# A four-block gated cross-attention stack on one Trainium2 core: loading, four attentions and three feed-forwards re-ordered

## The chip, the cores and the metric

The program runs on one core of one Trainium2 chip. The core has five engines that run their own instruction streams: TensorE (PE in the profile; its weight loads are PEld), VectorE (DVE), ScalarE (ACT), GpSimd (POOL) and SyncE (SP), which here only starts transfers. The metric is the time of one execution on the device in microseconds (us), the median of three runs.

## The reference

`x` is `[8, 128, 128]` (8 batches of 128 tokens of 128 features), the context `ctx` is `[8, 77, 128]`, all float32. Four blocks run in a row, each an attention over the context and a feed-forward, each with a layer norm before it and a gated addition behind it:

```python
x = x + tanh(g_xattn[l]) * attention_l(layernorm(x), ctx)
x = x + tanh(g_ffn[l])   * feedforward_l(layernorm(x))      # l = 0, 1, 2, 3

# attention 0
q = ctx @ W.T + b;  a = softmax(x @ q.T);  relu((a @ ctx) @ W.T + b)
# feed-forward 0: one scale for the whole tensor, codes of 8 bits
scale = sigmoid(clip) * max(abs(x)) / 127;  xq = clip(round(x / scale)) * scale
h = silu(xq @ Wg.T) * (xq @ Wu.T);  fake_quant(h) @ Wd.T
# attention 1: 8 heads of 16;  feed-forward 1: ternary weights, one scale per token
# attention 2 (x is the first operand, ctx the second, per batch)
sim = (x @ w1)[:, None] + (ctx @ w2)[None] + (x * w3) @ ctx.T + b
hq = softmax(sim) @ ctx;  hc = softmax(max(sim, axis=ctx)) @ x
concat(x, hq, x * hq, x * hc) @ W_qv + b
# feed-forward 2: FP4, one scale per block of 16 features
scale = max(max(abs(block)) / 6, 1e-12);  q = nearest(block / scale) * scale
h = silu(fp4(x) @ fp4(Wg).T) * (fp4(x) @ fp4(Wu).T);  fp4(h) @ fp4(Wd).T
# attention 3: 16 heads of 8
# feed-forward 3: one scale for the whole tensor, codes of 16 bits
out = quant16(gelu(quant16(x) @ W_in + b_in)) @ W_out + b_out
```

## The kernel before

The whole program is one function with a block for each engine, written out by hand; every engine runs its instructions in the order of the text and waits on named semaphores. No scheduler moves anything. Everything lives in SBUF: `X` holds the stream with the tokens on the 128 partitions and (batch, feature) along the free axis; `C` is the context. Work is done in two halves `g` of four batches each, so that one half's step on an engine stands beside the other half's on another.

**Engines in a layer.** VectorE takes statistics (`bn_stats`, `bn_aggr`), GpSimd makes the inverse root `rstd` from the variance (lines 545 and 547), VectorE makes `Z`, the normalised stream (line 973), TensorE transposes it (line 1519) and ScalarE copies the transpose out of PSUM into `ZT` (`evac`, line 662). VectorE adds the layer's output to `X` (for instance line 1404).

**Start.** SyncE issues the loads in one order: both halves of `x`, the context `C`, the weight `W0` with its bias as a column and as a row, then the other weights. GpSimd makes the constants, takes the first `rstd`, and clears the padded buffers `SP`, `VC1` and `VC3` (lines 558 to 563). TensorE begins with 7 fillers. A filler (`keep_busy`, line 1499) is a product of 512 columns into an unused PSUM bank, whose result nobody reads:

```python
def keep_busy(n, bank_):
    for _ in range(n):
        mm(bank_[:, :], identb[:, :], identb[:, :].unsqueeze(1).to_broadcast([P, 4, P]),
           start=True, stop=True)
```

The first attention then makes the context's product `TQT` (line 1514), the scores (1529), the values `U0` (1535, with a product of a row of ones and the bias behind each, 1536), transposes the probabilities (1541) and makes the output (1550). VectorE makes the softmax in between and, beside it, quantises weights.

**Codes of feed-forward 0 and 3.** The scale needs the maximum over all partitions: VectorE reduces along the free axis, TensorE transposes the column to one row, VectorE reduces it to one number, and TensorE multiplies it by a row of ones to put it on all partitions (`global_max`, two trips). Then VectorE multiplies `Z`, rounds it by adding and subtracting 12582912.0, TensorE transposes the codes, and VectorE takes them out of PSUM. The inner activations are coded likewise for half of the tokens at a time.

**Head attentions (`attention()`, lines 1655 to 1755).** Queries of one quadrant of heads are multiplied by block-diagonal keys `KB1` and `KB3` (built by GpSimd, line 552, `block_keys`), so that scores of all heads lie in one row; the work runs in units, 4 of two batches for 8 heads, 8 of one batch for 16 heads. For each unit TensorE makes scores (line 1682), VectorE maximum and difference, ScalarE the exponential into `SP`, TensorE transposes it in 10 pieces (1695), ScalarE and VectorE copy them out, TensorE multiplies by the placed values `VC` (1712). The units overlap: scores of unit k+1 stand ahead of the transposes of unit k.

**Third attention (lines 1830 to 1874).** Scores of the halves (1837: the row of context terms; 1840), softmax over the context, and beside it the second softmax over tokens (`mxc`, `bt`, lines 1846 and 1849) whose column `ba` is multiplied into `Z` by eight products of one column (1854). From these VectorE makes the weights `WAD`, one for each batch. Attended context `HQ` (1861), then for each batch three products into one PSUM place: `ZT` by `WAD` (1870), `HQT` by `WQV` (1871), `ZHT` (their elementwise product) by `WQV` (1872).

**Third feed-forward (lines 1363 to 1435).** `fp4_numbers` takes block maxima, scale, inverse and the scaled numbers on VectorE; `fp4_round` rounds them in two operations; GpSimd multiplies the rounded numbers by the scale (637); TensorE transposes the result, multiplies by the weights; VectorE multiplies the two inner products (1393). The inner product is quantised in four quarters (`n` from 2 to 5).

**Last feed-forward (lines 1925 to 1956).** As above, GELU on ScalarE, and the result scaled, added to `XB` (X plus bias, GpSimd line 653) and stored in two halves.

## Time and profile before

| | us |
|---|---|
| three runs | 323.42, 325.5, 329.43 (median 325.5) |
| the profiled execution | 325.33 |
| its span | 323.5 |
| PE busy | 249.4 (77%), 1406 instructions |
| PEld busy | 173.9 (54%) |
| DVE busy | 212.9 (66%), 535 instructions |
| ACT busy | 121.8 (38%), 212 instructions |
| POOL busy | 71.4 (22%), 89 instructions |

The span is the time from the first to the last instruction of the profiled execution; 1.8 us of the execution lie around it. Busy times add up instructions of an engine; matmuls are pipelined, and their ends are modelled. The mean granted clock of TensorE over the span is 0.858, where 1 is full speed. The eight layers take these stretches of the span: first attention with loading 0 to 36.5, first feed-forward to 73.2, first head attention to 115.6, second feed-forward to 144.6, third attention to 176.5, third feed-forward to 226.9, last head attention to 289.6, last feed-forward to 323.5.

### The profile page before, as it was taken

How to read it: one execution, taken by the hardware profiler on the slowest of the kernel's cores; microseconds unless marked ns; L12 is line 12 of the kernel's file. 1: busy time of each engine (PE TensorE's matmuls, PEld its weight loads, DVE VectorE, ACT ScalarE, POOL GpSimd, SP SyncE). 2: the span in 40 equal slices, each digit the busy share in tenths (PEclk: the TensorE clock that was granted, in tenths of full speed). 3: DMA queues.
4: the chain of work that ended last, by engine and by line, in shares of the span. 5: the costliest groups of instructions: out<-in, count | busy, mean ns of one | idle time of the engine just before them, and what ended most of it. 6: DMA issues, size and time to landing. Idle time of an engine off the chain costs nothing.

```text
span 323.5 us, 3931 instructions
## 1 busy us (share of the span) xinstructions
PE 249.4 (77%) x1406; PEld 173.9 (54%) x1408; DVE 212.9 (66%) x535; ACT 121.8 (38%) x212; POOL 71.4 (22%) x89
## 2 busy tenths in 40 slices
PE   5699964577499866678799298668499999876985
PEld 2466640363398631444488167355268878744355
DVE  7992778896756567875545938996464478266561
ACT  1312765316834344551120143334333354510720
POOL 4700340367693110014001210233000001030000
PEclk9999996559959997799959789799655699996999
DMA  6651012002220000000000000000000000000002
GB/s 179 156 156 35 0 17 25 0 2 15 12 16 5 2 0 0 0 2 1 0 2 0 0 0 2 0 0 1 0 2 1 2 0 2 0 0 0 2 0 66
DMA packets 25834, 5.70 MB, mean 18 GB/s; under 512 B 17772, under 2 KB 25558, under 8 KB 25814
## 3 DMA queue, kind: packets, MB, share of 16 engines
q1 hardware_dynamic: 25814, 5.45, 8.6%
q8 instruction: 11, 0.18, 0.2%
q14 instruction: 9, 0.07, 0.1%
HBM read 4.23 MB, written 0.52 MB: 15 GB/s over the span
## 4 chain that ended last, share of the span: by engine, by line
PE 52%; DVE 35%; ACT 4%; issue 3%; POOL 3%; DMA 1%; DVEq 0%; ACTq 0%; POOLq 0%
PE OB L1712 10%; DVE Z L973 6%; PE TB L1695 4%; PE SB L1682 4%; PE SB L1499 3%; PE SB L1942 3%; PE OB L1953 2%; POOL rstd L547 2%; PE TB L1519 2%; DVE mxu L1168 2%; DVE SP L1174 2%; PE OB L1499 2%; DVE HQ L1385 2%; PE OB L1536 2%; ACT HQ L662 2%
## 5 line engine op out<-in xcount | busy, mean ns | idle before, releaser
L545 POOL TENSOR_SCALAR veps<-meanvar 128x4 f32<-128x4 f32 x16 | 4.1, 253 | 163.1 <-DVE meanvar L958 163.1
L1499 PE MATMUL SB<-identb 128*128 128x512 bf16 x122 | 33.9, 410 | 3.8 <-DVE H L1393 2.7
L1712 PEld LDWEIGHTS OB<-VC,HQ 128*128 128x128 f32 x240 | 33.8, 226 | 2.3 <-issue 2.2
L1712 PE MATMUL OB<-VC,HQ 128*128 128x27 f32 (+2 forms) x240 | 33.8, 299 | 0.8 <-ACT HQ L662 0.8
L1168 DVE TENSOR_REDUCE mxu<-SB 128x8 f32<-128x616 f32 x24 | 18.1, 794 | 23.7 <-PE SB L1682 23.7
L662 ACT ACTIVATE HQ<-TB 128x512 f32<-128x512 f32 (+1 forms) x36 | 18.0, 525 | 36.3 <-PE TB L1695 35.5
L973 DVE TENSOR_SCALAR Z<-X,meanvar,rstd 128x128 f32<-128x128 f32 x64 | 25.5, 555 | 8.4 <-POOL rstd L547 8.4
L1695 PE MATMUL TB<-ident,SP 128*128 128x128 f32 x120 | 21.7, 326 | 2.7 <-ACT HQ L662 2.7
L1695 PEld LDWEIGHTS TB<-ident,SP 128*128 128x128 f32 x120 | 16.8, 171 | 6.6 <-issue 5.6
L1499 PEld LDWEIGHTS SB<-identb 128*128 128x128 bf16 x122 | 12.1, 104 | 14.9 <-DVE H L1393 2.8
L1682 PE MATMUL SB<-KB,TMP 32*128 32x154 f32 (+1 forms) x128 | 13.0, 506 | 8.4 <-DVE SP L1174 8.4
L1174 DVE TENSOR_TENSOR SP<-SB,mxu 128x616 f32<-128x616 f32 x24 | 17.9, 788 | 0.0
L953 DVE TENSOR_REDUCE hm<-H 128x1 f32<-128x512 f32 (+1 forms) x22 | 14.9, 682 | 3.8 <-ACT H L919 3.6
L804 ACT ACTIVATE SP<-SP 128x616 f32<-128x616 f32 x24 | 16.1, 710 | 3.2 <-DVE SP L1174 3.1
L547 POOL TENSOR_TENSOR rstd<-veps,minus_half 128x4 f32<-128x4 f32 x16 | 16.6, 1038 | 1.3
L1499 PE MATMUL OB<-identb 128*128 128x512 bf16 x47 | 14.5, 468 | 2.1 <-POOL identb L539 2.1
L1151 DVE RECIPROCAL rcu<-OB 128x16 f32<-128x16 f32 x12 | 3.0, 252 | 17.2 <-PE OB L1712 17.2
L552 POOL TENSOR_TENSOR KB<-A,hmask 128x154 f32<-128x154 f32 (+1 forms) x16 | 9.9, 653 | 19.5 <-ACT A L662 17.7
L1682 PEld LDWEIGHTS SB<-KB,TMP 32*128 32x128 f32 x128 | 6.4, 239 | 13.2 <-issue 13.2
L662 ACT ACTIVATE ZT<-TB 128x512 f32<-128x512 f32 x10 | 6.0, 596 | 16.0 <-PE TB L1519 16.0
L919 ACT ACTIVATE H<-SB,bin,gs 128x512 f32<-128x512 f32 x8 | 6.2, 777 | 14.2 <-PE SB L1942 13.7
L967 DVE BATCH_NORM_STATS2 stats<-X 128x6 f32<-128x128 f32 x48 | 10.4, 280 | 1.1 <-DMA X<-in_x 0.8
(327 smaller groups left out, 536.1 us busy)
## 6 DMA issues: line engine op xcount, KB each, us to landing
X<-in_x SPq DMA_DIRECT2D x2, 256.0 KB, 3.2
out<-TMP SPq DMA_DIRECT2D x2, 256.0 KB, 2.3
C<-in_ctx SPq DMA_DIRECT2D x1, 308.0 KB
WF<-in_L_ffn_w_gate SPq DMA_DIRECT2D x2, 128.0 KB, 3.2
WF<-in_L_ffn_w_up SPq DMA_DIRECT2D x2, 128.0 KB, 3.1
WF<-in_L_ffn_w_gate SPq DMA_DIRECT2D x1, 256.0 KB, 2.9
WF<-in_L_ffn_w_up SPq DMA_DIRECT2D x1, 256.0 KB, 3.3
WF<-in_L_ffn_w_down SPq DMA_DIRECT2D x1, 256.0 KB, 4.0
```

Source lines behind the costliest of these rows:

```text
L547: v.tensor_tensor(rstd[:, b], veps[:, b], minus_half[:, b], ALU.pow).then_inc(s_rstd, 1)
L662: act(dst, src, ACT.Copy).then_inc(name, 1)
L804: act(part, part, ACT.Exp).then_inc(s_a_exp, 1)
L953: return v.tensor_reduce(dst, src, axis, ALU.max, apply_absolute_value=True)
L967: step(v.bn_stats(stats[:, b, :], X[:, b, :]))
L973: ts(Z[:, b, :], X[:, b, :], meanvar[:, b, 0:1], rstd[:, b:b + 1], ALU.subtract, ALU.mult).then_inc(s_z_ready, 1)
L1168: step(v.tensor_reduce(most(i), hd.piece_of_scores(SB4, i), AX.X, ALU.max))
L1174: tt(SP[:, u % 2, at:at + PIECE].rearrange("p (j h s) -> p j h s", j=rows, s=S), hd.piece_of_scores(SB4, i), most(i).unsqueeze(3).to_broad ...
L1499: mm(bank_[:, :], identb[:, :], identb[:, :].unsqueeze(1).to_broadcast([P, 4, P]), start=True, stop=True)
L1682: last = mm(SBK[j][:, i * hd.cols:(i + 1) * hd.cols], QT[q, b, :], kb[q, b, :, :].rearrange("p h s -> p (h s)"), start=True, stop=True)
L1695: last = tr(TB[(3 * n + t) % 2][:, (k - k0) * P:(k - k0 + 1) * P], SP[:, u % 2, k * P:(k + 1) * P], ident[:, :])
L1712: last = mm(OB[0][:, at:at + k], PTT[:, u % 2, i * hd.ch + c, :], vc[:, u * hd.ub + i, c, 0:k], start=(c == 0), stop=(c == hd.ch - 1), ski ...
```

## The change

Parts of every engine's program are written in another order, and some are replaced. The arithmetic of the reference stays, except that where the order of two multiplications is free it is used.

**Loading and first attention.** The second half of `x` is loaded behind `C` and `W0`, and the bias gets a semaphore of its own. GpSimd clears only the padding of `SP`, ahead of the first statistics; ScalarE clears `VC1` and `VC3`.
```diff
+            load_x(0)
...
             load(C[:, :, :], ctx_in.rearrange("b s d -> s b d"), s_ld_ctx)
             load(W0[:, :], a0_w, s_ld_a0)
-            load(b0col[:, :], a0_b.rearrange("(p a) -> p a", a=1), s_ld_a0)
-            load(b0row[:, :], a0_b.rearrange("(a p) -> a p", a=1), s_ld_a0)
+            load_x(1)
+            load(b0col[:, :], a0_b.rearrange("(p a) -> p a", a=1), s_ld_b0)
+            load(b0row[:, :], a0_b.rearrange("(a p) -> a p", a=1), s_ld_b0)
...
+            v.memset(WD2T[:, 2, :], 0.0).then_inc(s_pads, 1)
+            v.memset(SP[:, :, :].rearrange("p u (b k) -> p (u b) k", b=2)[:, :, H1.width:H1.pad], 0.0).then_inc(s_pads, 1)
+            v.memset(V1[:, :, :, H1.e:H1.e + 1], 1.0).then_inc(s_v_ones, 1)
+            v.memset(V3[:, :, :, H3.e:H3.e + 1], 1.0).then_inc(s_v_ones, 1)
             rsqrt(0, 0)
             rsqrt(0, 1)
-            v.memset(WD2T[:, 2, :], 0.0).then_inc(s_pads, 1)
-            v.memset(SP[:, :, :], 0.0).then_inc(s_pads, 1)
-            v.memset(VC1[:, :, :, :], 0.0).then_inc(s_v_zero, 1)
-            v.memset(VC3[:, :, :, :], 0.0).then_inc(s_v_zero, 1)
-            v.memset(V1[:, :, :, H1.e:H1.e + 1], 1.0).then_inc(s_v_ones, 1)
-            v.memset(V3[:, :, :, H3.e:H3.e + 1], 1.0).then_inc(s_v_ones, 1)
...
+            for vc in (VC1, VC3):
+                flat = vc[:, :, :, :].rearrange("p b c k -> p (b c k)")
+                evac(flat, zero[:, 0:1].to_broadcast(list(flat.shape)), s_v_zero)
```
Ahead of the piece, GpSimd makes the constants; the piece itself is GpSimd's program from the cast of the identity on. Before:
```order
L539 CAST identb<-ident 128x128
L545 TENSOR_SCALAR veps<-meanvar 128x4
L547 TENSOR_TENSOR rstd<-veps,minus_half 128x4
L545 TENSOR_SCALAR veps<-meanvar 128x4
L547 TENSOR_TENSOR rstd<-veps,minus_half 128x4
L558 MEMSET WD2T 128x128
L559 MEMSET SP 128x2560
L560 MEMSET VC 128x2040
L561 MEMSET VC 128x2160
L562 MEMSET V 77x64
L563 MEMSET V 77x128
```
After:
```order
L549 CAST identb<-ident 128x128
L566 MEMSET WD2T 128x128
L567 MEMSET SP 128x4x24
L568 MEMSET V 77x64
L569 MEMSET V 77x128
L555 TENSOR_SCALAR veps<-meanvar 128x4
L557 TENSOR_TENSOR rstd<-veps,minus_half 128x4
```
The memsets stand ahead of the statistics' inverse roots, the two of `VC` have left the engine, and `SP`'s is 4 by 24 elements instead of 2560.

TensorE begins with 9 fillers, transposes the first half of `Z` ahead of the context's product, makes the first half's scores ahead of the second half's transposes, and writes the bias of `U0` by one product of 512 columns for each half. VectorE's statistics go by halves, and the softmax is interleaved with the weights' quantisation.
```diff
+            scores0(0)
+            transpose_z(0, 1, 2 * HB, banks=OB)
+            scores0(1)
+
+            eng.wait_ge(s_ld_b0, 32)
+            for g in range(2):
+                mm(OB[g][0:S, :], ones[0:1, 0:S], b0row[:, :].unsqueeze(1).to_broadcast([1, HB, P]),
+                   start=True, stop=False)
                 for i, b in halves(g):
-                    o = OB[g][0:S, i * P:(i + 1) * P]
-                    mm(o, CT[:, b, :], W0T[:, :], start=True, stop=False)
-                    last = mm(o, ones[0:1, 0:S], b0row[:, :], start=False, stop=True)
+                    last = mm(OB[g][0:S, i * P:(i + 1) * P], CT[:, b, :], W0T[:, :], start=False, stop=(i == HB - 1))
                 last.then_inc(s_u0_psum, 1)
```
**First and last feed-forward.** `global_max` is one product of the maxima, broadcast along the free axis, by the identity; each partition then holds all 128 of them and reduces its own row. `Z` is transposed and copied out before its scale is known (`z_transposed_for_codes`), and scaled and rounded there. The inner activations are coded chunk by chunk (six in the first, eight in the last), and TensorE multiplies each chunk as it comes. The weight maxima `w2a` stand between the two halves' normalising of the first feed-forward, the product `R2T` behind its second maximum, a table load for SiLU ahead of the first attention's last step on ScalarE. `XB` waits for the last `Z`. The output leaves in three pieces, of 4, 2 and 2 batches.
```diff
+            def global_max(k):
+                eng.wait_ge(s_g_pm, k + 1)
+                mm((SBK[1] if k == 0 else OB[0])[:, 0:P], pm[:, 0:1].to_broadcast([P, P]), ident[:, :],
+                   start=True, stop=True).then_inc(s_g_rows, 1)
...
-            def global_max(k):
-                eng.wait_ge(s_g_pm, k + 1)
-                tr(OB[0][0:1, 0:P], pm[:, 0:1], ident[:, :]).then_inc(s_g_row, 1)
-                eng.wait_ge(s_g_max, k + 1)
-                mm(OB[0][:, P:P + 1], ones[0:1, :], gm[0:1, k:k + 1], start=True, stop=True).then_inc(s_g_bc, 1)
...
+            done = scaled(0)
+            for n in range(6):
+                after = scaled(n + 1) if n < 5 else None
+                rounded(n, done)
+                done = after
...
             eng.wait_ge(s_x_ready, XR[7])
+            eng.wait_ge(s_z_ready, 16 * HB)
             eng.wait_ge(s_tbo, 1)
             v.tensor_tensor(XB[:, :, :], X[:, :, :],
                             tbo[:, :].unsqueeze(1).to_broadcast([P, B, P]), ALU.add).then_inc(s_xb, 1)
...
+            for c in range(4):
+                eng.wait_ge(s_f3_code, c + 1)
+                if c == 0:
+                    eng.wait_ge(s_f3_qi, 1)
+                for i in range(HB):
+                    last = mm(OB[0][:, i * P:(i + 1) * P], HQ[:, c * HT + i * P:c * HT + (i + 1) * P],
+                              WOUTd[:, c, :], start=(c == 0 and i == 0), stop=(c == 3), skip_group_check=True)
```
**Block-diagonal keys.** GpSimd builds the last attention's keys (`KB3`) no longer behind those of the first head attention but behind the second feed-forward's codes of weights and its second inner product (`s_h_ready` 8: six of the first feed-forward, two of the second):
```diff
             eng.wait_ge(s_hmasks, 2)
+            eng.wait_ge(s_zct0, 2)
             block_keys(H1, KT1, KB1, hmask1, s_kb1, 2)
-            block_keys(H3, KT3, KB3, hmask3, s_kb3, 4)
...
-            eng.wait_ge(s_wf1_round, 1)
+            eng.wait_ge(s_wf1_code, 1)
             v.memset(H2P[0][:, :, I0:384], 0.0).then_inc(s_pads, 1)
+            eng.wait_ge(s_h_ready, 8)
+            block_keys(H3, KT3, KB3, hmask3, s_kb3, 4)
             rsqrt(4, 0)
```
**Third attention.** The probabilities of the first half are transposed and multiplied ahead of the column `ba`; `z_times_hq` and `added_weights` alternate on VectorE; the output goes operand by operand over four batches.
```diff
-            eng.wait_ge(s_wad, B)
-            for g in range(2):
+                    mm(y(i), HQT[:, b, :], WQV[:, 1, :], start=(i == 0), stop=False, skip_group_check=True)
                 eng.wait_ge(s_zht, g + 1)
                 for i, b in halves(g):
-                    o = SBK[g][:, i * P:(i + 1) * P]
-                    mm(o, ZT[:, b, :], WAD[:, b, :], start=True, stop=False)
-                    mm(o, HQT[:, b, :], WQV[:, 1, :], start=False, stop=False)
-                    last = mm(o, ZHT[:, b, :], WQV[:, 2, :], start=False, stop=True)
+                    mm(y(i), ZHT[:, b, :], WQV[:, 2, :], start=False, stop=False, skip_group_check=True)
+                eng.wait_ge(s_wad, HB * (g + 1))
+                for i, b in halves(g):
+                    last = mm(y(i), ZT[:, b, :], WAD[:, b, :], start=False, stop=True, skip_group_check=True)
```
TensorE's program from the transposed maxima `mxc` to the end of the first half's output, before (`SB` is a PSUM bank, `TB` another, the products of `identb` are fillers):
```order
L1846 MATMUL TB<-ident,mxc 8x128
L1499 MATMUL SB<-identb 128x512 x6
L1849 MATMUL TB<-ident,bt 128x8
L1499 MATMUL SB<-identb 128x512
L1541 MATMUL SB<-ident,SG 77x128 x4
L1854 MATMUL TB<-ba,Z 128x1 x8
L1499 MATMUL SB<-identb 128x512 x4
L1541 MATMUL SB<-ident,SG 77x128 x4
L1861 MATMUL OB<-HQ,C 128x128 x8
L1499 MATMUL SB<-identb 128x512 x2
L1870 MATMUL SB<-A,ZT 128x128
L1871 MATMUL SB<-WQV,A 128x128
```
After:
```order
L2004 MATMUL TB<-ident,mxc 8x128
L1647 MATMUL SB<-identb 128x512 x7
L1693 MATMUL SB<-ident,SG 77x128 x4
L1647 MATMUL SB<-identb 128x512 x2
L2009 MATMUL TB<-ident,bt 128x8
L2014 MATMUL OB<-HQ,C 128x128 x4
L1693 MATMUL SB<-ident,SG 77x128 x4
L2021 MATMUL TB<-ba,Z 128x1 x8
L2014 MATMUL OB<-HQ,C 128x128 x4
L2030 MATMUL SB<-WQV,A 128x128 x4
L2033 MATMUL SB<-WQV,A 128x128 x4
L2036 MATMUL SB<-A,ZT 128x128 x4
```
The one-column products have moved behind the first half's attended context and the second half's transposes, and the products by `WAD` (L2036, L1870 before) behind the other two operands'.

**Third feed-forward.** For the stream, block maxima are taken of `mean - x`, which ScalarE makes (`less_mean`), and `rstd` is multiplied into the scale afterwards (`fp4_spread`, `fp4_z_scale`; GpSimd's `rsqrt_and_guard` makes the bound for tiny blocks); the sign comes back with the -1.0 of `inner2`. VectorE multiplies the first half's rounded numbers by the scale itself. `added5(0)`, the first half's addition to `X`, stands ahead of the last rounding. TensorE has 26 fillers where it had 12 and 13.
```diff
+            added4(0)
+            stats_of(5, 0, XR[4] + 1)
+            added4(1)
+            top_a = fp4_top(0)
+            eng.wait_ge(s_x_ready, XR[4] + 2)
+            token_stats(5, 4)
+            token_stats(5, 5)
+            spread_a = fp4_spread(0, top_a)
+            token_stats(5, 6)
+            inverse_a = fp4_inverse(0, spread_a)
+            token_stats(5, 7)
+            fp4_numbers(0, inverse_a)
+            mean_and_variance(1)
+            fp4_z_scale(0)
+            fp4_round(0, HB * P // 16)
+            eng.wait_ge(s_f4_r, 1)
+            tt(half(ZQ, 0).rearrange("p b (k s) -> p (b k) s", s=16),
+               F4N[:, 0:HB * P].rearrange("p (k s) -> p k s", s=16),
+               f4s[:, 0:HB * P // 16].unsqueeze(2).to_broadcast([P, HB * P // 16, 16]), ALU.mult).then_inc(s_f4_done, 1)
...
+            added5(0)
+            fp4_round(5, NB4)
+            eng.wait_ge(s_f4_r, 6)
```
**Head attentions.** 23 fillers are put into each:
```diff
                 scores(0)
+                keep_busy(10, OB[1])
                 for k in range(hd.units + 2):
                     if k + 1 < hd.units:
                         scores(k + 1)
+                    if k == 0:
+                        keep_busy(5, OB[1])
...
                         transpose_probabilities(k)
+                    if k < 2:
+                        keep_busy(4, OB[1])
```
TensorE's program of the last head attention from the first scores on, before:
```order
L1682 MATMUL SB<-KB,TMP 128x308 x8
L1695 MATMUL TB<-ident,SP 128x128 x10
L1682 MATMUL SB<-KB,TMP 128x308 x4
L1712 MATMUL OB<-VC,HQ 128x27 x9
L1712 MATMUL OB<-VC,HQ 128x18
```
After:
```order
L1833 MATMUL SB<-KB,TMP 128x308 x4
L1647 MATMUL OB<-identb 128x512 x10
L1833 MATMUL SB<-KB,TMP 128x308 x4
L1647 MATMUL OB<-identb 128x512 x5
L1846 MATMUL TB<-ident,SP 128x128 x10
L1647 MATMUL OB<-identb 128x512 x4
L1833 MATMUL SB<-KB,TMP 128x308 x4
```
The fillers stand behind the first scores, behind the second, and behind the transposes of the first two units.

## Rows read from the trace of the kernel before

**Rows 1.** The page's chain that ended last: shares of the span by engine.
```profile
PE 52%; DVE 35%; ACT 4%; issue 3%; POOL 3%; DMA 1%; DVEq 0%; ACTq 0%; POOLq 0%
```
**Rows 2.** Windows by stage: stretch, length, busy time and instructions of each engine, clock, DMA.
```profile
core 0: us, PE busy (x) PEld busy (x) DVE busy (x) ACT busy (x) POOL busy (x), PEclk, DMA share, GB/s
0.00:36.50 36.50, 29.61 (x106) 19.67 (x107) 25.80 (x70) 10.23 (x21) 10.56 (x22) 1.00 0.44 117
...
73.20:115.60 42.40, 34.29 (x262) 26.80 (x263) 25.33 (x65) 23.02 (x40) 24.98 (x21) 0.92 0.16 10
...
144.60:176.50 31.90, 27.93 (x154) 20.52 (x153) 16.09 (x57) 4.78 (x10) 5.08 (x6) 0.84 0.00 1
176.50:226.90 50.40, 35.54 (x195) 25.18 (x193) 39.03 (x94) 16.67 (x28) 10.96 (x13) 0.90 0.00 0
226.90:289.60 62.70, 55.22 (x355) 42.18 (x355) 34.35 (x79) 26.07 (x51) 2.57 (x5) 0.78 0.00 1
```
**Rows 3.** Timeline of TensorE, first attention: start, duration, engine, line, operation, out<-in, count.
```profile
19.07 0.63 PE L1535 MATMUL OB<-W0T,CT 128*77 128x128 f32 x2
...
28.55 0.70 PE L1536 MATMUL OB<-b0row,ones 1*77 1x128 f32 x2
...
31.09 3.75 PE L1550 MATMUL OB<-SG,HQ 77*128 77x128 f32 x16
```
**Rows 4.** Windows of 4 us in the third attention, columns as in rows 2.
```profile
160.00:164.00 4.00, 4.00 (x20) 3.17 (x21) 1.24 (x6) 0.07 (x1) 0.00 (x0) 0.62 0.00 0
...
172.00:176.00 4.00, 4.00 (x36) 3.75 (x35) 2.23 (x10) 0.00 (x0) 0.60 (x2) 1.00 0.00 0
```
**Rows 5.** Timeline of VectorE and GpSimd at the start (in brackets: idle before, releaser).
```profile
6.54 1.11 DVE L973 TENSOR_SCALAR Z<-X,meanvar,rstd 128x128 f32<-128x128 f32 x4 [0.31 <-POOL rstd L547]
...
7.88 6.90 DVE L973 TENSOR_SCALAR Z<-X,meanvar,rstd 128x128 f32<-128x128 f32 x4 [0.23 <-POOL rstd L547]
...
11.85 1.90 POOL L561 MEMSET VC<- 128x2160 f32 x1
```
**Rows 6.** Timeline of GpSimd in the first feed-forward: the last attention's keys.
```profile
62.05 6.66 POOL L552 TENSOR_TENSOR KB<-A,hmask 128x308 f32<-128x308 f32 x8 [17.74 <-ACT A L662]
```
**Rows 7.** Timeline of GpSimd and VectorE in the third feed-forward.
```profile
183.41 1.06 POOL L637 TENSOR_TENSOR ZQ<-HQ,f4m 128x512 f32<-128x512 f32 x1 [4.13 <-DVE HQ L1385]
183.96 0.54 DVE L1369 TENSOR_SCALAR f4s<-f4a 128x32 f32<-128x32 f32 x1
```
**Rows 8.** Timeline, end of the third attention and third feed-forward.
```profile
175.77 0.75 DVE L1404 SCALAR_TENSOR_TENSOR X<-SB,tg,X 128x512 f32<-128x512 f32 x1 [0.54 <-PE SB L1872]
...
184.52 1.11 PE L1519 MATMUL TB<-ident,ZQ 128*128 128x128 f32 x4 [6.20 <-POOL ZQ L637]
...
213.98 0.88 DVE L1383 SCALAR_TENSOR_TENSOR HC<-HQ 128x704 f32<-128x704 f32 x1
```
**Rows 9.** Timeline of TensorE: a run of fillers, then scores of the last attention.
```profile
185.43 4.36 PE L1499 MATMUL OB<-identb 128*128 128x512 bf16 x13
...
246.79 1.41 PE L1682 MATMUL SB<-KB,TMP 32*128 32x308 f32 x8
...
255.52 1.26 PE L1682 MATMUL SB<-KB,TMP 32*128 32x308 f32 x8
...
261.06 0.80 PE L1682 MATMUL SB<-KB,TMP 32*128 32x308 f32 x8
...
266.13 0.80 PE L1682 MATMUL SB<-KB,TMP 32*128 32x308 f32 x8
```
**Rows 10.** Timeline of the last feed-forward: GpSimd, VectorE, TensorE.
```profile
289.53 2.34 POOL L653 TENSOR_TENSOR A<-X,tbo 128x1024 f32<-128x1024 f32 x1
289.59 3.13 DVE L973 TENSOR_SCALAR Z<-X,meanvar,rstd 128x128 f32<-128x128 f32 x4 [1.47 <-POOL rstd L547]
...
298.37 8.36 PE L1942 MATMUL SB<-ZT,WINT 128*128 128x512 f32 x16
...
312.66 7.38 PE L1953 MATMUL OB<-WOUTd,HQ 128*128 128x128 f32 x64 [0.43 <-DVE HQ L1476]
```

595 lines of the change are left out of this document (350 added, 245 removed).

## Prediction

> **What bounds the kernel now.** I read four views in this order: busy time and granted clock by stage, the chain that ended last, the timeline of each stage, and the waits. The chain runs through TensorE for half of the span and through VectorE for a third [rows 1], and changes hands at almost every step: eight layers in a row, each needing the whole of the one before. So no engine's total is the bound, and I price each stage by what ends last in it. The stage table [rows 2] gives the lengths of those that change most: 36.5 us for loading and first attention, 42.4 for the first head attention, 31.9 and 50.4 for the third attention and feed-forward, 62.7 for the last head attention. Its clock column matters as much as its busy columns: in the last head attention the mean is 0.78, and since the two levels are 1.0 (2.4 GHz) and 0.5 (1.2 GHz), 0.44 of 62.7 us, some 27 us, ran at the lower one. In the first head attention (0.92) it is about 7 us.
>
> The column is not to be believed in the first 36 us. It says 1.00 there, but sixteen f32 passes take 3.75 us, 0.234 each [rows 3], where 36 passes of the same kind fill 4.00 us, 0.111 each, in a stretch that is at the full level [rows 4]. The start runs at the lower level throughout.
>
> **Loading and first attention, by 5.4.** VectorE normalises the first four tokens' Z in 1.11 us and the second four in 6.90, because GpSimd's memsets run beside them until 13.75 [rows 5]. The change gives the two large ones (VC) to ScalarE, which waits for data then anyway, cuts SP's to its padding, and puts all of it ahead of the first statistics. The two ScalarE writes are some 4 us from 2.1 on by my estimate and end before the context is transposed, so I cost them at nothing; uncovered they would cost up to 4. X's second half is now loaded behind C and W0, and its statistics come after the first Z: 7.65 + 1.3 for statistics + 1.35 for the inverse root + 1.1 puts the second Z at 11.45, not 14.78. Scores of the first half go ahead of the second half's transposes, and the last scores end at 16.8, 2.3 earlier. Then the sixteen alternating products of U0 (the first starts at 19.07, the last at 28.55, [rows 3]: 0.63 apart, 10.1 us) become eight at 0.46 (two passes of 0.234) and two biases of 512 columns at about 1.7: 7.1. Gain 2.3 + 3.0, with the outputs' shorter wait 5.4. The bound below: 2 us, if the late X or C holds the chain.
>
> **First feed-forward, by 3.3.** The global maximum needs one TensorE round trip instead of two (by my estimate 0.45 each time), but the first is paid back by the weight maxima now put in front of it. The rounding goes in six pieces through VectorE, ScalarE and TensorE, and the block-diagonal keys of the last attention, 6.66 us of GpSimd beside it [rows 6], leave this stage. By steps VectorE's last statistics come 3.0 us sooner, of which ScalarE's copies and table load ahead of the next stage leave 1.8 to 3.9; I take 2.8.
>
> **Second feed-forward, slower by 2.8.** Those 6.66 us land here, at the second product H. A tiny VectorE operation that should take under 0.2 took 0.54 and ended at 184.50, when GpSimd's operation ended at 184.47 [rows 7]: it stood still for it. Eight small scale operations stand in the 6.7 us; each meets one of eight GpSimd operations of 0.83 and waits some 0.35 on average. VectorE is the bound there, nothing hides it. Bounds 0 and 6.
>
> The Trainium skill (SBUF — State Buffer, section SBUF: two separate sides) says that VectorE and GpSimd hold the shared port pair for a whole instruction, and that a VectorE operation with two SBUF inputs is locked out by a GpSimd one that reads SBUF. The rows agree [rows 5, 7]. By the page the loss is what I took; if small operations slipped through, the sum would be 4.3 better (2.8 here, 1.5 in the last stage).
>
> **Third attention, by 7.8.** Bias rows and shorter fillers bring the second scores 1.25 forward. The first half's probabilities are now transposed and multiplied before the eight one-column products, and the output products are ordered by operand, so that only the last four of a half wait for the added weights. At 0.111 a pass [rows 4] the output (48 passes) takes 5.3 and starts at 162.4; the second X update comes at 167.9 instead of 175.77 [rows 8]. This holds only if the clock does: before, it fell as the one-column products began (0.62 in the four microseconds around them, [rows 4]), and the mean of 0.84 [rows 2] makes it some 10 us at the lower level. Now denser work stands in front of them, so I take the full level; at 0.22 a pass from there on the gain is 1.3, and that is the other bound.
>
> **Third feed-forward, by 6.4.** Before, the codes of the first half wait for statistics, inverse root and normalising; the transposes of them start 8.75 after the second X update (175.77 to 184.52, [rows 8]). Now the block maxima are taken of x minus mean (ScalarE), and the scale is spread and multiplied afterwards: update 0.75, maximum 0.69, the four interleaved statistics 0.9, spread and inverse 0.5, product 0.7, aggregation 0.4, ScalarE 0.7, two roundings 1.4, product 0.7 put it at 6.5. The second half's codes and the first inner products then overlap, and VectorE is full from 10.6 after the update to the fourth rounding: 4.1 for eight inner products, 9.7 for four maxima, inverses and scalings, 5.3 for three roundings of two 0.88 operations [rows 8], 1.2 idle, 20.3. So that rounding ends 30.9 after the update; before, what follows it started at 213.98, 38.2 after: 7.3 gained. The tail gives 0.9 back: the first half's X update now stands ahead of the fifth rounding and waits 2.5 for GpSimd, a transpose and a product.
>
> **Head attentions, by 1.5 and 6.0.** 23 fillers go into each. Thirteen such fillers took 4.36 [rows 9], 0.335 on average; with the levels a factor of two apart I take it that about half ran at 0.43 and the rest at 0.215, that is, that a run of them raises the clock. In the last attention unit three to unit four took 8.73, units five to six 5.07 [rows 9]; with the clock up from the first unit, 7.0 come back over units two to five. The ten behind the first scores lie beside some 3 us of VectorE's maxima and differences; at the low level they take 4.3, so about 1.0 is paid. In the first attention 3.2 is to be had, and 1.7 goes to the 13 fillers that stand in TensorE's own queue.
>
> **Last feed-forward, by 5.9.** GpSimd's X plus bias starts beside the last Z and makes it 3.13 instead of 1.1 [rows 10]; now it waits for Z. It then stands beside the combination of the two maxima (two SBUF inputs), which by the lock above waits until 293.1. Z is transposed before its scale is known, so no transposes follow it: the big products start at 295.85, not 298.37 [rows 10], and at the full level, where the first used to be at the lower: 3.75 by the last GELU. The single round trip gives 0.25, codes by chunk and the last 256 columns' shorter tail 1.9: the 64 passes of 7.38 [rows 10] now begin after one chunk.
>
> **Sum.** 5.4 + 3.3 + 1.5 - 2.8 + 7.8 + 6.4 + 6.0 + 5.9 = 33.5. The profiled execution took 325.33 (span 323.5), the median of the three runs is 325.5, so the sum needs no correction: 325.3 - 33.5 = 291.8, say 292.
>
> **Rivals.**
> - *The clock falls in the third attention all the same.* For it: the one-column products are still there. Against: more work on either side of them. Its output then takes twice as long and the 26 fillers behind it are in the way at first: 6.5 + 1.5 lost, 300.
> - *The clock rises in the first microseconds.* Nine fillers now reach to the context's arrival, where seven left a gap. For it: thirteen raised it later [rows 9]. Against: f32 passes at 0.234 kept TensorE busy from 16 to 34 us without raising it [rows 3]. The U0 products, probabilities and outputs would take half, until ScalarE's table load is in the way: 5.6 more, 286. The Trainium skill (TensorE: Matmul & The Clock Gate, section What's actually happening) has activity release the throttle, which by itself would speak for this case.
> - *The fillers don't raise it in the last attention.* Then 6.0 is not gained and 23 of 0.43, less 3 of cover, cost 6.6: 304.6.
> - *Slower: the clock goes down and stays down in both head attentions,* because the fillers delay the transposes more than they fill. Price: (8.73 - 5.07) for five more units of the last and three of the first, 29.3, plus 13 uncovered fillers at 0.43 in each, 11.2, and the 7.5 not gained: 48, against 33.5: 340. It decides as soon as the loss passes 33.5, that is with four or five of those eight units at the low level. Against: the first of the two runs all but 7 us at the full level now.
>
> **How the numbers follow.** The forecast, 292, gets 0.50 (its own range 286 to 298, from the bounds of the second feed-forward and the start); the third attention at the low level 0.22; the early clock 0.15; fillers without effect 0.09; slower 0.04. The range from 284 to 303 holds all but the last two cases' upper parts and some below 284. A measurement of this kernel, whose three runs lay 1.8% apart, tells about 2% from no change, here 6.5 us: faster 0.94, same 0.02, slower 0.04.
>
> **What would show it.** Right: the second half of the first Z takes 1.1 and the first X is complete near 31; second X update of the third attention 22 to 24 us after its first Z (31 before); the last attention's scores 5.1 apart from the third unit on; its clock above 0.9; large products of the last stage 6 us after the last Z statistics. Wrong: small VectorE operations of the second feed-forward that take no longer than before, a clock near 0.5 in the output products of the third attention, or a last attention that still shows 8.7 us between scores. If the total is above 306, the fillers have cost what they were to bring.

## The result and the profile after

Four executions of the changed kernel took 287.43, 290.79, 291.05 and 292.95 us, median 290.92; the kernel before, four times beside it, 324.46. The ratio is 0.894, with a 95% interval from 0.883 to 0.906: faster, by some 33 us. 292 had been forecast, with a range of 284 to 303.

The profile is that of the execution of 292.95 us, the slowest of the four (span 291.2). The same kernel was profiled once more later (289.20, span 287.4); where a stage differs, the second stands beside the first.

To compare stages, I cut both spans where the last update of X ends in each layer (in the last layer, at the end of the span), and take the mean granted clock of each stretch. The gain "forecast" is the term of the sum.

| stage | before | after | again | gain (after, again) | forecast |
|---|---|---|---|---|---|
| loading, first attention | 36.51 | 27.11 | 29.22 | 9.4, 7.3 | 5.4 |
| first feed-forward | 35.43 | 32.41 | 29.81 | 3.0, 5.6 | 3.3 |
| first head attention | 41.24 | 41.53 | 40.74 | -0.3, 0.5 | 1.5 |
| second feed-forward | 33.57 | 33.71 | 32.41 | -0.1, 1.2 | -2.8 |
| third attention | 29.77 | 24.69 | 23.06 | 5.1, 6.7 | 7.8 |
| third feed-forward | 46.49 | 40.34 | 41.26 | 6.2, 5.2 | 6.4 |
| last head attention | 64.36 | 61.23 | 60.79 | 3.1, 3.6 | 6.0 |
| last feed-forward | 36.13 | 30.18 | 30.11 | 6.0, 6.0 | 5.9 |
| sum | 323.5 | 291.2 | 287.4 | 32.3, 36.1 | 33.5 |

So the total came out as forecast, but not by its terms: the start and the second feed-forward gave more, the third attention and the two head attentions less.

The column of the kernel before is one execution. Two more profiles of that kernel, each with one edit at its very start (both stand under the experiments), run the same instructions from the first feed-forward on. In them the first head attention took 45.60 and 46.50, the second feed-forward 32.18 and 32.19, the last head attention 64.36 and 62.46, and the last feed-forward 34.94 and 34.68. So the gain of a single stage is uncertain by 1 to 5 us, and in the first head attention even its sign depends on the profile that one compares with.

These are the windows of the profile after, cut in this way; the columns are those of [rows 2].

```profile
0.00:27.11 27.11, 20.89 (x100) 13.27 (x100) 16.47 (x64) 16.14 (x29) 5.03 (x22) 0.87 0.60 156
27.11:59.52 32.41, 24.43 (x108) 14.78 (x108) 28.85 (x77) 18.55 (x34) 7.55 (x14) 0.69 0.12 12
59.52:101.05 41.53, 36.69 (x287) 27.03 (x286) 25.65 (x66) 21.33 (x36) 23.79 (x19) 0.95 0.16 10
101.05:134.76 33.71, 23.48 (x128) 12.15 (x126) 26.10 (x85) 17.02 (x28) 8.02 (x13) 0.85 0.00 1
134.76:159.45 24.69, 22.07 (x137) 17.87 (x136) 13.50 (x51) 6.95 (x15) 5.12 (x6) 0.86 0.00 1
159.45:199.79 40.34, 31.50 (x186) 23.92 (x185) 32.84 (x72) 15.26 (x29) 12.34 (x14) 0.96 0.00 1
199.79:261.02 61.23, 54.92 (x377) 41.34 (x376) 35.93 (x85) 27.10 (x53) 2.53 (x4) 0.89 0.00 1
261.02:291.20 30.18, 23.71 (x124) 14.39 (x122) 19.07 (x48) 9.97 (x14) 3.61 (x3) 1.00 0.06 18
```

The clock column says where to look. The last feed-forward is at 1.00 and comes out as forecast. The third attention is at 0.86, though full clock was forecast; the last head attention has 0.89 where 0.79 stood before in the same cut.

**The start.** VectorE's timeline answers to [rows 5], TensorE's to [rows 3]:

```profile
6.47 1.11 DVE L1018 TENSOR_SCALAR Z<-X,meanvar,rstd 128x128 f32<-128x128 f32 x4 [1.48 <-POOL rstd L557]
...
10.26 1.12 DVE L1018 TENSOR_SCALAR Z<-X,meanvar,rstd 128x128 f32<-128x128 f32 x4 [0.64 <-POOL rstd L557]
...
26.39 0.72 DVE L1108 SCALAR_TENSOR_TENSOR X<-TMP,tg,X 128x512 f32<-128x512 f32 x1
```
```profile
2.19 3.64 PE L1647 MATMUL OB<-identb 128*128 128x512 bf16 x9 [2.19 <-POOL identb L549]
5.70 0.75 PE L1655 MATMUL TB<-ident,C 77*128 77x77 f32 x8
...
8.13 1.20 PE L1677 MATMUL SB<-CT,W0T 128*128 128x308 f32 x4
...
13.89 1.08 PE L1685 MATMUL OB<-b0row,ones 1*77 1x512 f32 x2
14.89 1.40 PE L1688 MATMUL OB<-W0T,CT 128*77 128x128 f32 x8
16.22 1.99 PE L1685 MATMUL OB<-b0row,ones 1*77 1x512 f32 x2
18.14 1.99 PE L1688 MATMUL OB<-W0T,CT 128*77 128x128 f32 x8
...
21.75 2.32 PE L1702 MATMUL OB<-SG,HQ 77*128 77x128 f32 x16
```
The context's transposes in the kernel before, which waited for its load:
```profile
7.09 1.29 PE L1507 MATMUL TB<-ident,C 77*128 77x77 f32 x8 [1.80 <-DMA C<-in_ctx]
```

The second half of Z takes 1.12 instead of 6.90, as forecast. What was not: the first product of the bias takes 1.08 and the second, the same instruction, 1.99. TensorE ran at the higher level from about 6 to 15 us, and again from about 23 on (the sixteen output passes take 2.32, where they took 3.75 before), and I had taken the lower one for the whole start. In the repeat the level fell at about 13, both products of the bias took 1.99, and the stage ended 2.1 later.

**The third attention.** TensorE behind the one-column products (L2021):

```profile
147.21 2.06 PE L2021 MATMUL TB<-ba,Z 128*128 128x1 f32 x16
149.13 2.05 PE L2014 MATMUL OB<-HQ,C 77*128 77x128 f32 x8
150.98 1.91 PE L2030 MATMUL SB<-WQV,A 128*128 128x128 f32 x8
152.68 1.92 PE L2033 MATMUL SB<-WQV,A 128*128 128x128 f32 x8
154.39 1.59 PE L2036 MATMUL SB<-A,ZT 128*128 128x128 f32 x8
155.82 1.06 PE L2030 MATMUL SB<-WQV,A 128*128 128x128 f32 x8
```

Eight passes take 1.06 at full level and 1.9 here; the clock fell again at the place where it fell before [rows 4], but was back after some seven microseconds (in the repeat after some three and a half). Against 1.06 each, the four long rows lost 3.2 (0.99 + 0.85 + 0.86 + 0.53).

**The last head attention.** Scores and, at the end, the products with the values:

```profile
214.57 0.80 PE L1833 MATMUL SB<-KB,TMP 32*128 32x308 f32 x8
220.17 0.80 PE L1833 MATMUL SB<-KB,TMP 32*128 32x308 f32 x8
225.25 0.80 PE L1833 MATMUL SB<-KB,TMP 32*128 32x308 f32 x8
...
241.35 2.31 PE L1863 MATMUL OB<-VC,HQ 128*128 128x27 f32 x20
...
246.16 3.06 PE L1863 MATMUL OB<-VC,HQ 128*128 128x27 f32 x20 [0.46 <-ACT HQ L684]
...
253.41 4.29 PE L1863 MATMUL OB<-VC,HQ 128*128 128x27 f32 x20
```

Units three to four lie 5.60 apart instead of 8.73 [rows 9], then 5.08: the middle is at full level, as forecast. But the same twenty products take 2.31 at 241, 3.06 at 246 and 4.29 at 253. The clock now falls in the last two units, which it had not done in the profile of the kernel before, and part of the gain goes back there. It had done so in another profile of that kernel, the one with nine fillers at the start below: there the last twenty products took 4.29, at a granted clock of 0.50 from 277 to 290.

### The profile page after: what moved, and what is told of

It reads as the page before. It is cut to its first block and busy times, and to the rows that moved or that the text cites. A ratio compares the mean times of both kernels' runs of the same rounds, so it can differ in the third digit from the quotient of the medians.

```text
span 291.2 us, 4024 instructions
## 1 busy us (share of the span) xinstructions
PE 237.7 (82%) x1433; PEld 164.8 (57%) x1433; DVE 198.4 (68%) x541; ACT 132.3 (45%) x234; POOL 68.0 (23%) x92
## 5 line engine op out<-in xcount | busy, mean ns | idle before, releaser
L1647 PE MATMUL SB<-identb 128*128 128x512 bf16 x114 | 31.6, 411 | 0.9 <-ACT H L964 0.9
L1863 PEld LDWEIGHTS OB<-VC,HQ 128*128 128x128 f32 x240 | 30.8, 209 | 1.9 <-issue 1.9
L1863 PE MATMUL OB<-VC,HQ 128*128 128x27 f32 (+2 forms) x240 | 30.7, 283 | 0.7 <-ACT HQ L684 0.7
L1647 PE MATMUL OB<-identb 128*128 128x512 bf16 x96 | 24.9, 407 | 2.2 <-POOL identb L549 2.2
L1846 PE MATMUL TB<-ident,SP 128*128 128x128 f32 x120 | 19.5, 301 | 3.4 <-ACT HQ L684 3.4
L1018 DVE TENSOR_SCALAR Z<-X,meanvar,rstd 128x128 f32<-128x128 f32 x56 | 15.6, 343 | 8.5 <-POOL rstd L557 8.5
L1846 PEld LDWEIGHTS TB<-ident,SP 128*128 128x128 f32 x120 | 15.2, 157 | 6.5 <-issue 6.1
L1647 PEld LDWEIGHTS OB<-identb 128*128 128x128 bf16 x96 | 9.4, 104 | 13.3 <-issue 3.4
L1833 PE MATMUL SB<-KB,TMP 32*128 32x154 f32 (+1 forms) x128 | 9.6, 392 | 1.8 <-DVE SP L1234 1.8
L1663 PE MATMUL TB<-ident,Z 128*128 128x128 f32 x40 | 6.7, 294 | 3.9 <-DVE Z L1018 3.8
```

The costliest lines, as they stand in the source:

```text
L1018: ts(Z[:, b, :], X[:, b, :], meanvar[:, b, 0:1], rstd[:, b:b + 1], ALU.subtract, ALU.mult).then_inc(s_z_ready, 1)
L1833: last = mm(SBK[j][:, i * hd.cols:(i + 1) * hd.cols], QT[q, b, :], kb[q, b, :, :].rearrange("p h s -> p (h s)"), start=True, stop=True)
L1846: last = tr(TB[(3 * n + t) % 2][:, (k - k0) * P:(k - k0 + 1) * P], SP[:, u % 2, k * P:(k + 1) * P], ident[:, :])
L1863: last = mm(OB[0][:, at:at + k], PTT[:, u % 2, i * hd.ch + c, :], vc[:, u * hd.ub + i, c, 0:k], start=(c == 0), stop=(c == hd.ch - 1), ski ...
```

## The experiments

All times are medians of as many executions as are named, with the kernel before run beside them on the same chip (its median lay between 324.8 and 327.0). The stages are cut as above, in one profile each.

**Seven fillers at the start.**
```diff
-            keep_busy(9, OB[0])
+            keep_busy(7, OB[0])
```


> The changed kernel with 7 fillers at the start instead of 9. Nothing else differs. Theory A (the two fillers, which close the gap to the context's arrival, raise the clock at the start): the transposes of the context and the products of the start go back to the lower level, 0.234 a pass, and the second half of the first X update ends near 31 instead of 27.1, where the forecast had put it: about 4 us slower, 295. Theory B (the denser order of the real products raises it, whatever the fillers do): the update still ends within 0.5 of 27.1, and the time stays within 1 us of 290.9.

Measured: 289.57 (287.29 to 292.15, 4 runs); the update ends at 29.02. That is 1.9 later than in the first profile of the changed kernel, but kernels with all nine fillers ended it at 28.55, 29.05, 29.22 and 29.85 too. The context's product takes 1.20, as with nine. Only the eight transposes ahead of it are still at the lower level:

```profile
5.30 1.28 PE L1655 MATMUL TB<-ident,C 77*128 77x77 f32 x8
```

They take 1.28 here, and 0.70 to 1.17 in the ten profiles with nine fillers. So the two fillers are not what raised the clock, though it may rise a little sooner with them; my rival's reason was wrong, though its clock came.

**The order of the loads alone, and the two fillers alone, in the kernel before.**
In the first, x's second half is taken from ahead of C; in the second, `keep_busy(7, ...)` becomes `keep_busy(9, ...)`.
```diff
             load(W0[:, :], a0_w, s_ld_a0)
+            load_x(1)
```


> The kernel before with one edit: the second half of x is loaded behind C and W0. Theory A (it is the gap in front of the context, 5.29 to 7.09, that holds the clock down at the start, and the order of the loads closes it): the context's transposes start before 6, its product takes 1.20 instead of 2.42, and half of the first stage or more runs at the higher level. Theory B (the rest of the changed order is needed for the clock): the product takes 2.42 although the context is there, and the first stage ends within 1.5 us of 36.5.

> The kernel before with one edit: 9 fillers at the start instead of 7, which leaves 0.9 of the gap of 1.8 us ahead of the context's transposes. Theory A (any work in the gap raises the clock): the context's product takes 1.20 instead of 2.42. Theory B (only a gap closed altogether does, or other work): it takes 2.42 again and the first stage ends near 36.5.

Measured: 328.41 and 326.32, one execution each, beside 327.03 for the kernel before. TensorE with the loads in the new order, then with nine fillers in the old order:

```profile
2.12 3.00 PE L1502 MATMUL OB<-identb 128*128 128x512 bf16 x7 [2.12 <-POOL identb L542]
5.68 0.75 PE L1510 MATMUL TB<-ident,C 77*128 77x77 f32 x8 [0.56 <-DMA C<-in_ctx]
...
7.33 1.30 PE L1517 MATMUL SB<-CT,W0T 128*128 128x308 f32 x4 [0.37 <-ACT W0T L665]
8.72 0.66 PE L1522 MATMUL TB<-ident,Z 128*128 128x128 f32 x4
16.10 1.11 PE L1522 MATMUL TB<-ident,Z 128*128 128x128 f32 x4 [6.72 <-DVE Z L976]
```
```profile
2.12 4.02 PE L1499 MATMUL OB<-identb 128*128 128x512 bf16 x9 [2.12 <-POOL identb L539]
7.28 1.29 PE L1507 MATMUL TB<-ident,C 77*128 77x77 f32 x8 [1.14 <-DMA C<-in_ctx]
...
9.25 2.42 PE L1514 MATMUL SB<-CT,W0T 128*128 128x308 f32 x4 [0.47 <-ACT W0T L662]
```

With the context there at 5.68 TensorE waits 0.56 behind the fillers, and the next products run at the higher level; with a wait of 1.14 they do not. The load order alone brings the early clock. Each of these is one profile; but the context's product takes 1.20 in all eleven profiles of the changed kernel and its versions, and 2.42 in both with the old order. With nine fillers in the old order the first stage took 35.74, so theory B of that run holds. In the kernel with the new load order alone the early clock is lost again: the second half of Z is held up by GpSimd's memsets, TensorE waits 6.72 us for it, and then runs at 1.11 for four transposes instead of 0.66. Its first stage took 37.78, longer than before. So theory A's mechanism holds and its price does not: the loads bring the clock, and other edits must keep work there to use it. That these are the moved memsets and the order by halves is read from the two timelines; no run tests it by itself.

**No fillers in the head attentions.** The 10, 5 and 4 + 4 fillers of `attention()` left out in both.
```diff
                 scores(0)
-                keep_busy(10, OB[1])
```


> The changed kernel without the 23 fillers in each of the two head attentions. Theory A (the forecast: they give 1.5 and 6.0): 7.5 us slower, 298, with a granted clock near 0.78 in the last head attention. Theory B (the trace after: the units in the middle gained 6.8, but the clock fell in the last two units, at 247 to 261, and took 4 back): without the fillers that late fall does not come, and the loss is what the two stages gained by their marks, 2.8 us, 294. Theory C (a low stretch only changes its place): within 1 us of 290.9.

Measured: 297.36 (296.45 to 303.99, 4 runs), 6.4 more than 290.92: theory A's size. The last head attention took 70.64 at a granted clock of 0.69, against 61.2 at 0.89. The first took 37.71, 3 to 4 less than with fillers. Theory B's late fall came all the same: the clock was at 0.5 from 253 to 264 in this kernel, without any fillers. That fall is not the fillers' doing.

**Fillers in the last attention only.** In the first, the three lines are under `if l == 6`.

> The changed kernel with the 23 fillers in the last head attention only, none in the first. Theory A (by the marks of the run without any: the first head attention took 37.7 there and 40.7 to 41.5 with them, the last 70.6 and 61.2 to 62.3): the first attention's fillers cost 3.0, so this is 3 us faster than the changed kernel, 287 to 288. Theory B (the fillers of the first also keep the clock up in what follows, or its shorter time was that run's clock alone): the second feed-forward or the last attention gets longer by as much, and the time stays within 1 us of 290.

Measured: 294.54 (290.08 to 296.64, 4 runs), beside 327.03 for the kernel before. The ratio is 0.896 (interval 0.885 to 0.907), against 0.894 for the changed kernel: not told apart from it, and not the 3 us faster of theory A. This is what one profile hid. Here the windows of the first head attention, without fillers, in the profile of this kernel and in that of the kernel without any:

```profile
58.39:101.45 43.06, 36.27 (x249) 28.82 (x250) 25.73 (x65) 20.54 (x35) 23.74 (x19) 0.80 0.16 9
```
```profile
60.17:97.88 37.71, 30.35 (x250) 23.38 (x250) 25.57 (x65) 20.33 (x35) 23.74 (x19) 0.95 0.18 11
```

The same instructions take 37.7 or 43.1, as the clock falls in the middle of the stage briefly or for long (a mean of 0.95 or 0.80). A forecast of 3 us from the marks of a single profile was taken from a lucky one. The seven profiles with all 23 fillers lie between, 39.61 to 41.53: against the lucky one the fillers cost some 3 us, against the other they save some 2.

**The 64-column products.**
```diff
-                last = mm(TB[0][:, b:b + 1], Z[:, b, :], ba[:, b:b + 1], start=True, stop=True)
+                last = mm(TB[0][:, 64 * b:64 * (b + 1)], Z[:, b, :], ba[:, b:b + 1].to_broadcast([P, 64]), ...)
...
-            step(v.tensor_copy(hcT[:, :], TB[0][:, 0:B]))
+            step(v.tensor_copy(hcT[:, :], cols(TB[0], 64, B)[:, :, 0]))
```


> The changed kernel with the third attention's eight one-column products made 64 columns wide (the column repeated; only the first of the 64 is read). Theory A (the clock falls because of these one-column products): it stays at 1.0 from 148 to 156, the products behind them take 1.06 for eight passes instead of 1.9 to 2.05, and the stage takes 21.5 instead of 24.7: 3.2 us faster, 287.7. Theory B (the fall has another cause, before them or outside of this stage): the products behind them still take 1.9 or more, and the time stays within 1 us of 290.9.

Measured: 285.30 (285.10 to 287.75, 5 runs), 5.6 less than the changed kernel, and 4.3 less than the version with seven fillers at the start (289.57), which ran on the same chip. TensorE at the same place:

```profile
145.26 1.90 PE L2021 MATMUL TB<-ba,Z 128*128 128x64 f32 x16
146.99 1.11 PE L2014 MATMUL OB<-HQ,C 77*128 77x128 f32 x8
147.94 1.06 PE L2030 MATMUL SB<-WQV,A 128*128 128x128 f32 x8
```

The sixteen passes take no longer 64 columns wide (1.90) than one column wide (2.06; 1.84 in the repeat), and what follows runs at full level. The stage took 21.44 or 21.45 in this and in the four other profiles with this edit, and 23.06 to 24.70 in the six of the changed kernel and its versions without it. Theory A: 3.2 of the 5.6 are in this stage by the first profile of the changed kernel, 1.6 by its repeat; the rest lies in others and in the clock of single runs.

**The keys earlier.** The call of `block_keys(H3, ...)` moved on GpSimd from the second feed-forward to the first head attention, ahead of `rsqrt(3, 0)`.

> The changed kernel with GpSimd's block-diagonal keys of the last attention put behind its last weight operation in the first head attention (where it idles from 88.3 to 93.1) instead of into the second feed-forward. Theory A (the forecast's price of the collision): 2.8 us faster, 288. Theory B (the rows after: only two small VectorE operations are long, 0.41 for 0.14 and 0.67 for 0.15): 0.8 faster. Theory C: the inverse root behind the keys comes late, from 94.5 to 96, but before the normalising at 98.8, so nothing is lost in the first head attention; if it is, that stage is longer than 41.5.

Measured: 288.93 (284.75 to 290.28, 4 runs). The total does not tell 0.8 from 2.8. The rows do: GpSimd's keys and the small VectorE operations beside them, in the changed kernel, and the first of the same operations here:

```profile
112.87 5.32 POOL L562 TENSOR_TENSOR KB<-A,hmask 128x308 f32<-128x308 f32 x8 [9.29 <-DVE H L1322]
...
114.50 0.41 DVE L1336 TENSOR_TENSOR hc<-hm,us 128x2 f32<-128x2 f32 x1
...
115.43 0.15 DVE L1340 TENSOR_SCALAR hr<-hc 128x2 f32<-128x2 f32 x1
...
116.09 0.21 DVE L1344 TENSOR_SCALAR co<-hr,td 128x2 f32<-128x2 f32 x1
...
116.88 0.67 DVE L1349 SCALAR_TENSOR_TENSOR cs<-cr,us 128x2 f32<-128x2 f32 x1
118.07 0.14 DVE L1336 TENSOR_TENSOR hc<-hm,us 128x2 f32<-128x2 f32 x1
```
```profile
111.76 0.15 DVE L1335 TENSOR_TENSOR hc<-hm,us 128x2 f32<-128x2 f32 x1
...
113.93 0.15 DVE L1348 SCALAR_TENSOR_TENSOR cs<-cr,us 128x2 f32<-128x2 f32 x1
```

Two operations stood still beside the keys, for 0.27 and 0.52, and neither does without them: 0.8, theory B. Both have two tensors in SBUF as inputs. Those with one (`hr`, `co` and the reciprocal `cr`) took 0.15 to 0.21 beside the same keys and 0.16 to 0.22 without. The stage itself does not show the 0.8: it took 33.40 here, and 33.71 and 32.41 in the changed kernel. The first head attention did not get longer (39.61).

**Combinations.** GpSimd's X plus bias waits for the first GELU:
```diff
-            eng.wait_ge(s_z_ready, 16 * HB)
+            eng.wait_ge(s_gelu, 1)
```
First with the 64-column products, the early keys and fillers in the last attention only:

> The changed kernel with four edits: fillers in the last head attention only, the 64-column products, the keys behind the last weight operation of the first head attention, and GpSimd's X plus bias waiting for the first GELU instead of the last Z (the small combination of the two maxima took 1.74 beside it and 0.16 before, so 1.5). Theory A (each is worth what its rows say, one behind the other): 3.0 + 4 + 0.8 + 1.5, 9 us faster than the changed kernel, 281 to 282. Theory B (what the clock gives in one stage it takes in the next): 285, as with the 64-column products alone.

Measured: 286.78, but from 277.91 to 293.05 (6 runs), which supports neither theory. Then with all fillers back, and with ten of them in the first attention:

> The changed kernel with the 64-column products, the keys behind the last weight operation of the first head attention and GpSimd's X plus bias behind the first GELU; all 23 fillers stand in both head attentions. Theory A (the fillers of the first attention cost 3 us there, but keep the clock from falling in it, which made the version without them run from 277.9 to 293.1): 285.3 less 0.8 and 1.6, 283, and all of its runs within 3 us of each other. Theory B (the spread comes from the other edits): its runs are as far apart as those of the version without them, 10 us or more.

> As the run before, but in the first head attention only the 10 fillers behind the first scores, which stand beside VectorE's work (the second scores start 3.94 after the first with and without them); its other 13 are left out, those of the last attention stay. Theory A (the ten alone hold the clock): the first head attention takes 38 instead of 40.7, the time is 280, all runs within 3 us. Theory B (the other 13 are what holds it): its runs spread as without any, with the first attention at 43 in some, and the median is 285 or more.

Measured: 285.47 (282.41 to 288.17, 6 runs) and 287.37 (284.45 to 290.36, 6 runs). All fillers bring the spread from 15 us to 6, not to 3; theory A of the first of these two is right in its direction. With ten fillers the first head attention took 44.96 in the one profile, at 0.83, longer than in any of the seven with all 23. That speaks for the other 13, whose cost I had put at 1.7, as those that hold the clock; but the times with ten spread no wider than with 23, so it is not shown.

Last, the changed kernel and the version with all fillers side by side on one chip:

> The changed kernel once more, to see which of its stages repeat. Theory A (what moves from run to run is the clock alone): the stages that stood at the full level throughout repeat within 0.3 us, the last feed-forward 30.2 with the small combination of the maxima at 1.7, the second feed-forward with one operation of 0.4 and one of 0.67; the start ends between 27 and 30, the third attention takes 23 to 25 with products behind the one-column ones at 1.9 or more, the last head attention 61 to 63. Theory B (one of these was that run's own): the third attention or the last head attention comes out at 21.5 or 58, as in the runs with edits.

> The version with all fillers, 64-column products, early keys and late X plus bias once more, on the chip of the run before. Theory A (the three edits are worth 3.2 + 0.8 + 1.6 by their rows): 5.6 us faster than the changed kernel on the same chip. Theory B (the clock takes the other two back, since this version had the time of the 64-column products alone): 3 to 4 us faster.

Measured: 289.87 (286.29 to 294.55, 6 runs; ratio to the kernel before 0.887, interval 0.880 to 0.893) and 283.38 (280.44 to 286.80, 6 runs; 0.868, interval 0.863 to 0.873). The version is 6.5 us faster than the changed kernel, nearer to theory A's 5.6 than to theory B. The same version had taken 285.47 on another chip, though, 4.4 less than 289.87, so the size is uncertain by some 2. And by the marks of the two profiles the three edited stages give 1.6 (third attention), 0.6 (second feed-forward) and 1.5 (last feed-forward), 3.8 together with rounding, since the repeat of the changed kernel lost less in its third attention; 2.8 lie in the last head attention, which took 57.98 here, at 0.97, against 60.79 at 0.90. Which of this the edits brought, and which the clock of that execution, these runs do not tell. GpSimd and VectorE in the last stage, first in the changed kernel:

```profile
264.49 2.35 POOL L675 TENSOR_TENSOR A<-X,tbo 128x1024 f32<-128x1024 f32 x1 [1.28 <-issue]
265.12 1.74 DVE L1585 TENSOR_TENSOR pm<-gm,pm 128x1 f32<-128x1 f32 x1
```
```profile
256.01 0.16 DVE L1584 TENSOR_TENSOR pm<-gm,pm 128x1 f32<-128x1 f32 x1
...
260.99 2.36 POOL L674 TENSOR_TENSOR A<-X,tbo 128x1024 f32<-128x1024 f32 x1 [6.89 <-issue]
```

One element in each partition takes 1.74 beside GpSimd, from 265.12 to 266.86 where GpSimd ends at 266.84, and 0.16 without. The repeat of the changed kernel showed 1.75 at this place, 0.41 and 0.67 at the two of the second feed-forward, 1.98 and 1.89 behind the one-column products and 60.79 for the last head attention: most of these repeat, as theory A of that run has it, while the start (29.22) and the third attention (23.06 for 24.69) vary.

## Why the forecast was right, and which of its terms were not

**Right, with their terms.** The third feed-forward (6.4; 6.2 and 5.2). The first feed-forward (3.3; 3.0 and 5.6). The lock at the start: second Z in 1.12, and ScalarE's two writes, from 2.17 to 5.96, were over before its first copy of the context at 6.22, so they cost nothing, as taken. The last feed-forward (5.9; 6.0 twice): the big products start 6.3 after the last Z does (269.54 less 263.25), as the working had it (295.85 less 289.59), and the small combination waits for GpSimd as was said. Some luck is in this term. The sixteen big products took 8.36 in the profile of before that it was worked out from [rows 10], and 7.13 and 7.44 in the other two; against the length of the stage in those, 34.94 and 34.68, it gave 4.6 to 4.8.

**The signs.** Second Z and the large products of the last stage came as named, and the last attention's scores stood 5.08 apart, though from the fourth unit on. Three did not come as named: the first X was complete at 27 to 29 instead of 31, the second X update of the third attention stood 26.1 after its first Z (24.5 in the repeat) instead of 22 to 24, and the clock of the last attention was 0.89, below the 0.9 asked for. One sign of being wrong came in full, a clock of 0.5 in output products of the third attention, and another in part, since most small operations of the second feed-forward took no longer than before. Two sums of the working are off without moving a term: the parts listed ahead of the third feed-forward's first codes add up to 6.7 and not 6.5, and the fillers without effect would have cost 6.9 and not 6.6.

**The start was too low by 2 to 4 us.** The step that failed is "the start runs at the lower level throughout", carried over from the kernel before. I had counted the new load order only as a risk, that of a late X or C. It brings the context 1.4 us forward, to where the fillers end, and the clock is up until about 15 us, and again from about 23 on. That the order of the loads brings this is shown by the run with it alone. That the 1.8 us in which TensorE stood idle ahead of the context are what held the clock down before is one reading of the waits (1.80 and 1.14 against 0.56), but it is not shown, and it is not the whole of it: from 16 to 36 us TensorE was busy there without a break and stayed at the lower level. The rival had this effect, for another reason and larger (it put it to 5.6).

**The second feed-forward was charged 2.8 and lost 0.8.** The mechanism was right, the size wrong: the step that failed is that each of eight small operations meets one of GpSimd's, with 0.35 each. Two did, those with two inputs in SBUF; the prediction had quoted that condition and then charged all eight. The keys also took 5.32 in place of 6.66. For those that meet, the Trainium skill's rule (SBUF — State Buffer, section SBUF: two separate sides), by which a whole instruction of the one engine locks the other out, agrees with the rows: 1.74 beside GpSimd in the last stage, until that ends, and 0.16 without. The condition is not the whole of it: the 0.54 of [rows 7], from which the price came, is an operation with one tensor as input, of 32 columns.

**The third attention gave 5.1 to 6.7 for 7.8.** The new order is worth what was worked out, and more: at the full level the stage takes 21.44, 8.3 less than before. The step that failed was "denser work stands in front of them, so I take the full level". The work in front did not prevent it; the one-column products bring the clock down, as the run with 64 columns shows. The rival that had it fall priced the whole rest of the stage at the lower level (6.5 lost). It came back after some seven microseconds, 3.2 lost, and in the repeat after three and a half, 1.6 lost.

**The head attentions gave 2.8 and 4.1 for 7.5.** Taking the fillers out costs 6.4, close to the 7.5 that they were credited with, but not in the shares forecast: without them the last was 9.4 longer and the first 3.8 shorter, in one profile each, where 6.0 and 1.5 had been taken. The step that failed is to read what the clock costs in a head attention from one profile of before. A head attention has more than one length from run to run: the first took 41.24 in that profile and 45.60 and 46.50 in the two others of before, against which the changed kernel gains 4 to 6; and the clock's fall in the last units was not in that profile either. Why it falls there stays open: it came at about 248 in the changed kernel, 245 in its repeat, 253 without fillers and 277 in the kernel before with nine fillers at the start, and did not come in the five profiles in which the stage took 58.0. No run here was made to tell its cause.

So the total was right in part by luck: errors of both signs, by the first profiles +4 (start), +2.7 (second feed-forward) and -7.4 (third attention and head attentions), nearly cancelled and fell within the range that their bounds had made.

## What to carry to other kernels

When a stage runs at the lower clock, try the idle stretch or the run of narrow products right ahead of the fall before adding fillers. Here one wider operand gave 1.6 to 3.2 us and cost TensorE nothing. One moved load brought the early clock, which gave 2 to 4 us over the forecast with the rest of the new order, and nothing in the one run without it. The fillers of the first head attention cost 3 us where the clock held by itself. A stage whose clock falls in some executions has more than one length; price it from several profiles, of the kernel before too, and compare spreads as well as medians. A small VectorE operation beside a GpSimd one can wait for the end of it, but count those that do by their inputs and by the order of the two engines, instead of charging every operation.

## What was not expected of the hardware

- Sixteen passes of one column and of 64 columns took the same, 2.06 (1.84 in the repeat) and 1.90 us, so widening them cost nothing here, and the clock no longer fell behind them.
- The granted clock's column said 1.00 for the first 36 us of the kernel before, while eight context transposes took 1.29 there and 0.75 after, under the same 1.00. At the start of these spans the durations are to be believed, not the column.
- Behind a wait of 0.56 us after the first fillers the next products ran at the higher level, behind one of 1.14 they did not, with more fillers ahead of the second: two versions of the kernel before, one profile each.
